# Three full PSUM banks in place of four part-filled ones for the gated product of a conditioned FFN

## The chip, the cores and the metric

The kernel runs on one core of a Trainium2 chip. The metric is the device time in microseconds (us) of one launch: 196.42 us is the median of three runs (195.38 to 196.48). The engines are named as in the profile: PE (TensorE, matrix products, with PEld for its weight loads), ACT (ScalarE), DVE (VectorE), POOL (GpSimd) and SP (SyncE, which issues the DMAs).

## The reference, cut to what matters

The input x has 128 batches of 32 tokens of 256 values. A conditioning layer scales it, a quantised gated FFN with 704 hidden channels follows, and its result is added to x:

```
q_emb = relu(cond @ W3 + b3)                        # 128 x 256
h     = relu(((32*x + sum over tokens of x) * q_emb) @ W2 + b2)
hq    = round(h * 127/max|h|), and its scale        # per token
x1    = hq @ w13[0:704].T,  x3 = hq @ w13[704:1408].T
gated = relu(x1)**2 * x3
inner = gated * rsqrt(mean(gated**2) + 1e-5) * norm_w
out   = x + quantised(inner) @ w2.T
```

The product that the change touches is the line with x1 and x3: per token 256 values against 1408 columns, where the first 704 columns (x1) and the last 704 (x3) are used by different engines.

## The kernel before

The 4096 tokens are 32 tiles of 128. Every engine runs its own list of instructions in order, written by hand as a `step(s)` per tile, with tiles 0 to 3 and the last ones unrolled and a loop between them. Inside a step, different stages serve different tiles: in step s, PE forms the gated product of tile s (`up`), the conditioning product of tile s+3 (`condition`), turns the hidden values of tile s+1 and the gated ones of tile s-2 (`turn_hidden`, `turn_gated`, two and six 128-wide transposes), and forms the last product of tile s-3 (`down`). The engines meet only through semaphores: `done(engine, sem, tile)` makes an engine wait until `sem` counts that tile.

The product `up` is exact to about fp32: the weights are split into a rounded part `w13_hi` and a rest `w13_lo`, the 256 inputs are two blocks of 128, so each block of columns takes 2 x 2 = 4 matmuls that add up in PSUM. PSUM has banks of 512 fp32 columns per partition, and one matmul writes into one bank. Before, x1 lies in `ps_x1`, two banks with 352 columns used in each, and x3 likewise in `ps_x3`: four blocks of 352 columns, 16 matmuls per tile (L429).

What follows a tile's product, in order: ACT forms `r` = relu(x1 * scale) from `ps_x1` (L539), once `x1_ready` is counted, and `rr` = r squared (L542); DVE forms `g` = x3 * scale * rr from `ps_x3` (L581), once `x3_ready` and `rr_ready` are counted; ACT takes the sum of squares `gg` (L562), POOL the rms and a floor from it (L362 to L378), DVE the maximum and the step (L596, L629) and the rounded `gq` (L638); PE turns it (L440), ACT copies it to `iqT` (L528 to L531), PE forms the output (L460) and DVE adds x to it as `y` (L650). In the same DVE step stands `hq`, the rounded hidden values of tile s+2 (L617), which PE turns (L421) and ACT copies as `xqT` (L548) ahead of the product of that tile. PE may overwrite `ps_x1` of the tile before when `r_ready` is counted, and `ps_x3` when `g_ready` is.

In tile 0 the order differs: PE forms the x1 half, then the conditioning product of tile 2, and then the x3 half, whose weights are split later (`w13_split[1]`).

In the last three steps no conditioning product is left, and the output products of tiles 29 and 30 are formed in other banks than `ps_out` (`product_bank`).

Of the kernel before, what the change touches and what calls it, by code (L numbers as in the profile page):

```python
# [37 lines left out]
P = 128  # L38
# [24 lines left out]
def adaln_ffn_kernel(nc, x, x_turned, embed, w_cond, b2, w13, w2, norm_w, out):  # L63
# [5 lines left out]
    REST = H - KH * P  # L69
    TILES = B * N // P  # L70
    PER = P // N
    HB = H // 2
    HALF = P // 2
    BANK = 512
    assert PARTS == 2 and REST == HALF and HB <= BANK and P % N == 0 and TILES % 2 == 0

    x_t = x.rearrange("b n d -> (b n) d").rearrange("(t p) d -> t p d", p=P)
    out_t = out.rearrange("b n d -> (b n) d").rearrange("(t p) d -> t p d", p=P)
# [1 line left out]
    with ExitStack() as ctx:  # L80
        def sb(name, shape, dt=F32):
            return ctx.enter_context(nc.sbuf_tensor(name, shape, dt))

        def psum(name, shape, dt=F32):
            return ctx.enter_context(nc.psum_tensor(name, shape, dt))
# [13 lines left out]
        eps_col = sb("eps_col", [P, 1])  # L99
        floor_col = sb("floor_col", [P, 1])  # L100
        per_qmax = sb("per_qmax", [P, 1])
        w13_raw = sb("w13_raw", [P, PARTS, KD, H])
        w13_hi = sb("w13_hi", [P, PARTS, KD, H], F32R)
        w13_lo = sb("w13_lo", [P, PARTS, KD, H], F32R)
        w2_raw = sb("w2_raw", [P, KH + 1, D])
        w2_hi = sb("w2_hi", [P, KH + 1, D], F32R)
        w2_lo = sb("w2_lo", [P, KH, D], F32R)
# [35 lines left out]
        inv2 = sb("inv2", [P, 4])  # L143


        ps_x1 = psum("ps_x1", [P, 2, BANK])
        ps_x3 = psum("ps_x3", [P, 2, BANK])
        ps_h = psum("ps_h", [P, BANK])
        ps_turn_h = psum("ps_turn_h", [P, 2 * BANK], F16)
        ps_turn_g = psum("ps_turn_g", [P, 2 * BANK], F16)  # L150
# [109 lines left out]
        @block.sync  # L262
        def _(sp):
            def load_in(t):
                done(sp, zT_ready, t.ahead(-2))
                sp.dma_start(xT[:, t.j, :, :, :].rearrange("p k b n -> p (k b n)"), x_turned[bass.ds(t.index, 1), :, :]).then_inc(xT_loaded[t.j], 16)


            sp.dma_start(embed_sb[:], embed).then_inc(embed_loaded, 16)
            load_in(Tile(0, 0))  # L270
            sp.dma_start(w2c_sb[:], w_cond).then_inc(w_cond_loaded, 16)
            sp.dma_start(b2_rows[:], b2.partition_broadcast(P)).then_inc(b2_loaded, 16)
            sp.dma_start(w13_raw[:, 0, :, :], w13[:, 0, :, :]).then_inc(w13_loaded[0], 16)
            load_in(Tile(0, 1))
            sp.dma_start(w13_raw[:, 1, :, :], w13[:, 1, :, :]).then_inc(w13_loaded[1], 16)
# [24 lines left out]
            sp.dma_start(out_t[TILES - 1:TILES, :, :], y[:, slot(last), :]).then_inc(y_stored[last.j], 16)  # L300
            moved(sp, y_stored, last.ahead(-1))
            moved(sp, y_stored, last)

        @block.gpsimd
        def _(pool):
# [10 lines left out]

            def split_up(part, k):
                pool.wait_ge(w13_rounded[part], k + 1)
                pool.tensor_tensor(w13_lo[:, part, k, :], w13_raw[:, part, k, :], w13_hi[:, part, k, :].bitcast(F32),
                                   ALU.subtract).then_inc(w13_split[part], 1)  # L320

            def split_down(first, last):
# [64 lines left out]
        def _(pe):  # L387
# [16 lines left out]
            def condition(t):  # L404

                if t.first_is(0):
                    pe.wait_ge(w_cond_loaded, 16)
                done(pe, zT_ready, t)
                done(pe, hb_ready, t.ahead(-1))
                for k in range(KD):  # L410
                    last = pe.matmul(ps_h[:, 0:D], zT[:, t.j, k, :, :].rearrange("p b n -> p (b n)"), w2c_sb[:, k, :],  # L411
                                     start=(k == 0), stop=(k == KD - 1))
                last.then_inc(h_ready, 1)
# [7 lines left out]
                    last = pe.transpose(turn_h[:, k * P:(k + 1) * P], low[:, k * P:(k + 1) * P, 0], ident[:])  # L421
                last.then_inc(turn_h_ready, 1)

            def up(t, part, bank, ps):

                cols = slice(bank * HB, (bank + 1) * HB)
                parts = [(k, w) for k in range(KD) for w in (w13_hi, w13_lo)]
                for n, (k, w) in enumerate(parts):
                    last = pe.matmul(ps[:, bank, 0:HB], xqT[:, t.j, k, :], w[:, part, k, cols], start=(n == 0), stop=(n == len(parts) - 1))  # L429
                return last  # L430

            def turn_gated(t):
# [30 lines left out]
            def step(s):  # L463
                cond = s.ahead(COND_AHEAD)
                if s.live:
                    for part, ps, emptied, ready in ((0, ps_x1, r_ready, x1_ready), (1, ps_x3, g_ready, x3_ready)):
                        if s.first_is(0):
                            pe.wait_ge(w13_split[part], KD)
                        done(pe, xqT_ready, s)
                        done(pe, emptied, s.ahead(-1))  # L470
                        up(s, part, 0, ps)
                        up(s, part, 1, ps).then_inc(ready, 1)
                        if s.first_is(0) and part == 0:
                            condition(cond.ahead(-1))
                filling = s.live and s.before(DOWN_BEHIND)
                if filling:
                    turn_hidden(s.ahead(TURN_AHEAD))
                if cond.live and not s.first_is(-1):
                    condition(cond)
                if s.ahead(TURN_AHEAD).live and not filling:  # L480
                    turn_hidden(s.ahead(TURN_AHEAD))
                if s.ahead(-TURN_BEHIND).live and not s.first_is(TILES + 1):
                    turn_gated(s.ahead(-TURN_BEHIND))
                if s.ahead(-DOWN_BEHIND).live:
                    down(s.ahead(-DOWN_BEHIND))
                if s.first_is(TILES + 1):
                    turn_gated(s.ahead(-TURN_BEHIND))
# [4 lines left out]
        def _(act):  # L492
# [10 lines left out]
            def round_up(part, k):  # L503
                if k == 0:
                    act.wait_ge(w13_loaded[part], 16)
                act.activation(w13_hi[:, part, k, :], w13_raw[:, part, k, :], ACT.Copy).then_inc(w13_rounded[part], 1)

            def round_down(first, last):
                act.wait_ge(w2_loaded, 16)
# [23 lines left out]
            def step(s):  # L533
                t = s
                if t.live:

                    done(act, x1_ready, t)
                    done(act, inv1_ready, t)
                    act.activation(r[:, t.j, :].rearrange("p (b n) -> p b n", b=2), ps_x1[:, :, 0:HB], ACT.Relu,  # L539
                                   scale=inv1[:, t.j:t.j + 1]).then_inc(r_ready, 1)  # L540
                    done(act, r_ready, t)
                    act.activation(rr[:, t.j, :], r[:, t.j, :], ACT.Square).then_inc(rr_ready, 1)  # L542
# [30 lines left out]
        def _(dve):  # L573
# [3 lines left out]
            def gate(t):  # L577

                done(dve, x3_ready, t)
                done(dve, rr_ready, t)  # L580
                dve.scalar_tensor_tensor(out=g[:, t.j, :].rearrange("p (b n) -> p b n", b=2), in0=ps_x3[:, :, 0:HB],  # L581
                                         scalar=inv1[:, t.j:t.j + 1], in1=rr[:, t.j, :].rearrange("p (b n) -> p b n", b=2),
                                         op0=ALU.mult, op1=ALU.mult).then_inc(g_ready, 1)

            def weigh(t, h_tile):
# [166 lines left out]
```

## Time and profile before

| what | value |
|---|---|
| runs, median (range) | 196.42 us (195.38 to 196.48) |
| profiled execution: span, first to last instruction | 194.3 us (no other time is recorded for it) |
| PE busy | 180.0 us, 93% |
| DVE busy | 164.2 us, 85% |
| ACT busy | 145.7 us, 75% |
| POOL busy | 107.9 us, 56% |
| mean granted TensorE clock | 0.965 |
| matmuls of `up` (L429) | 512 of 352 columns |
| `r` (L539), `g` (L581) | 32 each, 849 ns and 950 ns |

The span is 2.1 us shorter than the median of the runs: the launch's ends lie outside it. Busy shares are means over a start, a long steady part and an end, which have different limits. In rows of the timeline a row begins with its start and its duration in us; `[0.56 <-PE ps_x L429]` says that the engine stood idle 0.56 us before it and what ended the wait. Matmuls are pipelined, so a matmul's own duration is longer than the distance to the next one; the distance of the starts is what each costs PE. The program's buffer numbers are left out, so `ps_x` in a row stands for both `ps_x1` and `ps_x3`.

### The profile page before, as it was taken

The numbers are of one execution on the slowest core, as the hardware profiler recorded it, in microseconds if no ns is written. First come the engines' busy times: TensorE is split into PE (matmuls) and PEld (weight loads), VectorE is DVE, ScalarE is ACT, GpSimd is POOL, SyncE is SP. The second block draws the span as 40 slices with busy tenths as digits, with TensorE's granted clock in tenths as the row PEclk, the third lists the DMA queues.
The fourth block names the chain that finished last, engine by engine and source line by source line (L and its number), as shares of the span: only waits on it lengthen the run. The fifth ranks groups of instructions, "written<-read, shape, count | busy, mean of one in ns | idle before, by whom it ended". The sixth has DMA issues, their size and how long they took to land.

```text
span 194.3 us, 4682 instructions
## 1 busy us (share of the span) xinstructions
PE 180.0 (93%) x1262; PEld 167.3 (86%) x1262; DVE 164.2 (85%) x389; ACT 145.7 (75%) x302; POOL 107.9 (56%) x303
## 2 busy tenths in 40 slices
PE   7348977999999999999999999999999999999983
PEld 4127965899999999999999999999999999999972
DVE  1076689999999999999999999999999999888881
ACT  3155576788888888888888888888888888888851
POOL 2287398666565655566666656565655666222220
PEclk9965897899999999999999999999999999999999
DMA  6953001112232221212222222222131232112203
GB/s 132 310 194 153 27 27 32 56 54 83 70 96 81 66 86 59 79 35 84 77 81 81 81 81 81 81 81 78 57 82 43 79 120 54 54 57 89 74 3 108
DMA packets 14840, 15.87 MB, mean 82 GB/s; under 512 B 1648, under 2 KB 14192, under 8 KB 14832
## 3 DMA queue, kind: packets, MB, share of 16 engines
q1 hardware_dynamic: 14832, 15.77, 26.9%
q8 instruction: 4, 0.07, 0.1%
q14 instruction: 4, 0.03, 0.1%
HBM read 11.57 MB, written 4.19 MB: 81 GB/s over the span
## 4 chain that ended last, share of the span: by engine, by line
PE 77%; DVE 7%; ACT 5%; DMA 4%; issue 3%; POOL 2%; SPq 1%; DVEq 0%; POOLq 0%
PE ps_x L429 36%; PE ps_out L460 19%; PE ps_h L411 15%; PE ps_turn_g L440 5%; DMA xT<-x_turned 4%; DVE g L581 3%; PE ps_turn_h L421 2%; ACT r L539 1%; ACT rr L542 1%; ACT iqT L528 1%; DVE gw L592 1%; DVE gmax L596 1%; ACT gg L562 1%; POOL rms L374 1%; DVE hq L617 0%
## 5 line engine op out<-in xcount | busy, mean ns | idle before, releaser
L429 PE MATMUL ps_x<-w_hi,xqT 128*128 128x352 f32 x256 | 84.2, 330 | 1.7 <-DVE g L581 1.1
L429 PE MATMUL ps_x<-w_lo,xqT 128*128 128x352 f32 x256 | 83.1, 328 | 0.0
L429 PEld LDWEIGHTS ps_x<-w_hi,xqT 128*128 128x128 f32 x256 | 49.3, 193 | 2.5 <-issue 2.2
L429 PEld LDWEIGHTS ps_x<-w_lo,xqT 128*128 128x128 f32 x256 | 49.2, 192 | 0.1
L460 PE MATMUL ps_out<-w_hi,iqT 128*128 128x256 f32 x180 | 46.8, 295 | 0.8 <-ACT iqT L528 0.8
L411 PE MATMUL ps_h<-w2c_sb,zT 128*128 128x256 f32 x128 | 36.1, 408 | 5.7 <-POOL zT L356 5.7
L539 ACT ACTIVATE r<-ps_x,inv 128x704 f32<-128x704 f32 x32 | 27.2, 849 | 15.4 <-PE ps_x L429 15.2
L581 DVE SCALAR_TENSOR_TENSOR g<-ps_x,inv,rr 128x704 f32<-128x704 f32 x32 | 30.4, 950 | 9.6 <-ACT rr L542 8.2
L460 PE MATMUL ps_out<-w_lo,iqT 128*128 128x256 f32 x150 | 37.1, 283 | 0.0
L362 POOL TENSOR_TENSOR var<-ss,eps_col 128x1 f32<-128x1 f32 x32 | 6.3, 196 | 54.8 <-ACT gg L562 54.8
L460 PEld LDWEIGHTS ps_out<-w_hi,iqT 128*128 128x128 f32 x180 | 34.0, 189 | 1.0 <-ACT iqT L528 1.0
L562 ACT ACTIVATE gg<-g 128x704 f32<-128x704 f32 x32 | 25.4, 794 | 9.8 <-DVE g L581 6.9
L411 PEld LDWEIGHTS ps_h<-w2c_sb,zT 128*128 128x128 f32 x128 | 24.6, 203 | 9.0 <-POOL zT L356 4.9
L592 DVE TENSOR_TENSOR gw<-g,normw_rows 128x704 f32<-128x704 f32 x32 | 28.4, 889 | 0.2
L460 PEld LDWEIGHTS ps_out<-w_lo,iqT 128*128 128x128 f32 x150 | 28.3, 189 | 0.0
L356 POOL TENSOR_TENSOR zT<-zT,total_q 128x256 f32<-128x256 f32 x32 | 25.5, 798 | 4.7
L596 DVE TENSOR_REDUCE gmax<-gw 128x1 f32<-128x704 f32 x32 | 28.0, 876 | 0.0
L542 ACT ACTIVATE rr<-r 128x704 f32<-128x704 f32 x32 | 25.3, 791 | 1.0
L348 POOL TENSOR_TENSOR zT<-xT,qemb_n 128x256 f32<-128x256 f32 x32 | 21.1, 660 | 8.5 <-ACT qemb_n L500 3.6
L528 ACT ACTIVATE iqT<-ps_turn_g 128x640 fp32r<-128x640 f16 x32 | 21.9, 686 | 2.2 <-PE ps_turn_g L440 2.2
L638 DVE TENSOR_SCALAR gq<-gw,s 128x704 f32<-128x704 f32 x32 | 21.6, 676 | 1.1
L622 DVE TENSOR_REDUCE total<-xT 128x8 f32<-128x256 f32 x32 | 13.1, 409 | 8.5 <-DMA xT<-x_turned 8.5
(60 smaller groups left out, 245.4 us busy)
## 6 DMA issues: line engine op xcount, KB each, us to landing
xT<-x_turned SPq DMA_DIRECT2D x32, 128.0 KB, 2.1
x_res<-x SPq DMA_DIRECT2D x32, 128.0 KB, 2.2
out<-y SPq DMA_DIRECT2D x32, 128.0 KB, 1.9
w_raw<-w SPq DMA_DIRECT2D x2, 704.0 KB, 7.7
w_raw<-w SPq DMA_DIRECT2D x1, 768.0 KB, 4.5
normw_rows<-norm_w SPq DMA_DIRECT2D x1, 352.0 KB, 5.7
w2c_sb<-w_cond SPq DMA_DIRECT2D x1, 256.0 KB, 4.2
embed_sb<-embed SPq DMA_DIRECT2D x1, 193.0 KB, 2.5
```

Of the source, the lines that this page charges most:

```text
L356: pool.tensor_tensor(zT[:, t.j, :, :, :], zT[:, t.j, :, :, :], total_q[:, t.j, :, :].unsqueeze(3).to_broadcast([P, KD, PER, N]), ALU.add). ...
L411: last = pe.matmul(ps_h[:, 0:D], zT[:, t.j, k, :, :].rearrange("p b n -> p (b n)"), w2c_sb[:, k, :], start=(k == 0), stop=(k == KD - 1))
L429: last = pe.matmul(ps[:, bank, 0:HB], xqT[:, t.j, k, :], w[:, part, k, cols], start=(n == 0), stop=(n == len(parts) - 1))
L460: last = pe.matmul(ps[:, 0:D], iqT[:, t.j, k, :], w[:, k, :], start=(n == 0), stop=(n == len(parts) - 1))
L528: act.activation(iqT[:, t.j, 0:KH, :].rearrange("p k n -> p (k n)"), turn_g[:, 0:KH * P], ACT.Copy, bias=-HALF_BIAS).then_inc(iqT_ready, 1)
L539: act.activation(r[:, t.j, :].rearrange("p (b n) -> p b n", b=2), ps_x1[:, :, 0:HB], ACT.Relu, scale=inv1[:, t.j:t.j + 1]).then_inc(r_read ...
L542: act.activation(rr[:, t.j, :], r[:, t.j, :], ACT.Square).then_inc(rr_ready, 1)
L562: act.activation(gg[:, t.j, :], g[:, t.j, :], ACT.Square, scale=H ** -0.5, accum_out=ss[:, t.j:t.j + 1]).then_inc(ss_ready, 1)
L581: dve.scalar_tensor_tensor(out=g[:, t.j, :].rearrange("p (b n) -> p b n", b=2), in0=ps_x3[:, :, 0:HB], scalar=inv1[:, t.j:t.j + 1], in1=rr ...
L592: dve.tensor_tensor(gw[:, t.j, :], g[:, t.j, :], normw_rows[:], ALU.mult).then_inc(gw_ready, 1)
L596: dve.tensor_reduce(gmax[:, t.j:t.j + 1], gw[:, t.j, :], AX.X, ALU.max, apply_absolute_value=True).then_inc(gmax_ready, 1)
L638: dve.tensor_scalar(gq[:, t.j, 0:H], gw[:, t.j, :], s2[:, col], MAGIC, ALU.mult, ALU.add).then_inc(gq_ready, 1)
```

## The change

The two PSUM tensors become one of three banks, `ps_x`, with the 1408 columns side by side: x1 in columns 0 to 703 and x3 in 704 to 1407. The product is formed in three blocks, of 512, 512 and 384 columns, so 12 matmuls per tile. The middle bank holds the last 192 columns of x1 and the first 320 of x3. `x1_ready` is counted after the second block and `x3_ready` after the third. PE waits for `r_ready` of the tile before ahead of the first block and for `g_ready` ahead of the second. In tile 0 the conditioning product of tile 2 follows the first block, and the second waits for both splits. The weights lie as [128, 2, 1408] in SBUF, so that a block can reach over both halves; each half's load now fills two runs of 704 floats per partition, where it was one of 1408. ACT and DVE read 704 neighbouring columns instead of two rows of 352.

```diff
-        w13_hi = sb("w13_hi", [P, PARTS, KD, H], F32R)
+        w13_hi = sb("w13_hi", [P, KD, PARTS * H], F32R)
...
-        ps_x1 = psum("ps_x1", [P, 2, BANK])
-        ps_x3 = psum("ps_x3", [P, 2, BANK])
+        ps_x = psum("ps_x", [P, 3 * BANK])
+        ps_x1, ps_x3 = ps_x[:, 0:H], ps_x[:, H:2 * H]
...
-            sp.dma_start(w13_raw[:, 0, :, :], w13[:, 0, :, :]).then_inc(w13_loaded[0], 16)
+            sp.dma_start(w13_raw[:, :, half(0)], w13[:, 0, :, :]).then_inc(w13_loaded[0], 16)
...
-            def up(t, part, bank, ps):
+            def up(t, bank):
 
-                cols = slice(bank * HB, (bank + 1) * HB)
+                cols = slice(bank * BANK, min((bank + 1) * BANK, PARTS * H))
                 parts = [(k, w) for k in range(KD) for w in (w13_hi, w13_lo)]
                 for n, (k, w) in enumerate(parts):
-                    last = pe.matmul(ps[:, bank, 0:HB], xqT[:, t.j, k, :], w[:, part, k, cols], start=(n == 0), stop=(n == len(parts) - 1))
+                    last = pe.matmul(ps_x[:, cols], xqT[:, t.j, k, :], w[:, k, cols], start=(n == 0), stop=(n == len(parts) - 1))
                 return last
...
                 if s.live:
-                    for part, ps, emptied, ready in ((0, ps_x1, r_ready, x1_ready), (1, ps_x3, g_ready, x3_ready)):
-                        if s.first_is(0):
-                            pe.wait_ge(w13_split[part], KD)
-                        done(pe, xqT_ready, s)
-                        done(pe, emptied, s.ahead(-1))
-                        up(s, part, 0, ps)
-                        up(s, part, 1, ps).then_inc(ready, 1)
-                        if s.first_is(0) and part == 0:
-                            condition(cond.ahead(-1))
+                    if s.first_is(0):
+                        pe.wait_ge(w13_split[0], KD)
+                    done(pe, xqT_ready, s)
+                    done(pe, r_ready, s.ahead(-1))
+                    up(s, 0)
+                    if s.first_is(0):
+                        condition(cond.ahead(-1))
+                        pe.wait_ge(w13_split[1], KD)
+                    done(pe, g_ready, s.ahead(-1))
+                    up(s, 1).then_inc(x1_ready, 1)
+                    up(s, 2).then_inc(x3_ready, 1)
...
-                    act.activation(r[:, t.j, :].rearrange("p (b n) -> p b n", b=2), ps_x1[:, :, 0:HB], ACT.Relu,
+                    act.activation(r[:, t.j, :], ps_x1, ACT.Relu,
                                    scale=inv1[:, t.j:t.j + 1]).then_inc(r_ready, 1)
```

PE's list, before, where tile 0's x1 half ends (line 411 is the conditioning product of tile 2):

```order
L429 MATMUL ps_x1<-w13_hi,xqT 128x352
L429 MATMUL ps_x1<-w13_lo,xqT 128x352
L411 MATMUL ps_h<-w2c_sb,zT 128x256 [waits hb_ready,zT_ready]
L411 MATMUL ps_h<-w2c_sb,zT 128x256
L429 MATMUL ps_x3<-w13_hi,xqT 128x352 [waits xqT_ready,w13_split1]
L429 MATMUL ps_x3<-w13_lo,xqT 128x352
```

The same place of PE's list after the change (415 is the conditioning product now, 433 the product `up`):

```order
L433 MATMUL ps_x<-w13_hi,xqT 128x512
L433 MATMUL ps_x<-w13_lo,xqT 128x512
L415 MATMUL ps_h<-w2c_sb,zT 128x256 [waits hb_ready,zT_ready]
L415 MATMUL ps_h<-w2c_sb,zT 128x256
L433 MATMUL ps_x<-w13_hi,xqT 128x512 [waits w13_split1]
L433 MATMUL ps_x<-w13_lo,xqT 128x512
L433 MATMUL ps_x<-w13_hi,xqT 128x512
L433 MATMUL ps_x<-w13_lo,xqT 128x512
L433 MATMUL ps_x<-w13_hi,xqT 128x384
```

The conditioning product of tile 2 stood behind the whole x1 half; now the last 192 columns of x1 are formed behind it, and `x1_ready` of tile 0 with them.

PE's list inside tile 1, as in every later tile, before, around the step from x1 to x3:

```order
L429 MATMUL ps_x1<-w13_lo,xqT 128x352
L429 MATMUL ps_x1<-w13_hi,xqT 128x352
L429 MATMUL ps_x1<-w13_lo,xqT 128x352
L429 MATMUL ps_x3<-w13_hi,xqT 128x352 [waits g_ready,xqT_ready]
L429 MATMUL ps_x3<-w13_lo,xqT 128x352
```

And after the change, from the end of the first block to the start of the third:

```order
L433 MATMUL ps_x<-w13_lo,xqT 128x512
L433 MATMUL ps_x<-w13_hi,xqT 128x512 [waits g_ready]
L433 MATMUL ps_x<-w13_lo,xqT 128x512
L433 MATMUL ps_x<-w13_hi,xqT 128x512
L433 MATMUL ps_x<-w13_lo,xqT 128x512
L433 MATMUL ps_x<-w13_hi,xqT 128x384
```

The wait for `g` of the tile before stood ahead of the 9th of 16 matmuls and stands ahead of the 5th of 12; x1 is complete after the 8th in both.

## Rows read from the trace of the kernel before

**Rows 1.** Page, part 1: engine, busy us (share of span), instructions.

```profile
PE 180.0 (93%) x1262; PEld 167.3 (86%) x1262; DVE 164.2 (85%) x389; ACT 145.7 (75%) x302; POOL 107.9 (56%) x303
```

**Rows 2.** Chain that ended last, in time order: start us, us, piece.

```profile
40.57 2.58 PE ps_x L429 x16
...
166.36 2.56 PE ps_x L429 x16
```

**Rows 3.** Timeline of PE, tiles 28 and 29: start us, us, instruction.

```profile
166.20 0.32 PE L429 MATMUL ps_x<-w_hi,xqT 128*128 128x352 f32 x1
...
168.76 1.03 PE L411 MATMUL ps_h<-w2c_sb,zT 128*128 128x256 f32 x4
...
170.24 0.28 PE L460 MATMUL ps_out<-w_lo,iqT 128*128 128x256 f32 x1
...
171.44 0.32 PE L429 MATMUL ps_x<-w_hi,xqT 128*128 128x352 f32 x1
```

**Rows 4.** Timeline of all engines around a tile in the steady part.

```profile
104.80 0.85 ACT L539 ACTIVATE r<-ps_x,inv 128x704 f32<-128x704 f32 x1 [0.56 <-PE ps_x L429]
...
105.13 0.28 DVE L617 TENSOR_SCALAR hq<-hs 128x256 f32<-128x256 f32 x1
...
106.58 0.95 DVE L581 SCALAR_TENSOR_TENSOR g<-ps_x,inv,rr 128x704 f32<-128x704 f32 x1 [0.31 <-ACT rr L542]
106.74 0.28 PE L421 MATMUL ps_turn_h<-ident,hq 128*128 128x128 f16 x2
```

**Rows 5.** Busy time by stretch (engines' us, instructions, PEclk, DMA share, GB/s).

```profile
60.00:160.00 100.00, 100.00 (x748) 96.29 (x746) 93.69 (x230) 82.56 (x173) 60.39 (x171) 1.00 0.26 77
```

**Rows 6.** Timeline of all engines in tile 0.

```profile
15.60 0.50 PE L429 MATMUL ps_x<-w_lo,xqT 128*128 128x352 f32 x1
...
16.39 1.32 POOL L356 TENSOR_TENSOR zT<-zT,total_q 128x256 f32<-128x256 f32 x1
...
17.36 0.50 PE L429 MATMUL ps_x<-w_lo,xqT 128*128 128x352 f32 x1
...
17.76 2.08 PE L411 MATMUL ps_h<-w2c_sb,zT 128*128 128x256 f32 x4
17.95 0.85 ACT L539 ACTIVATE r<-ps_x,inv 128x704 f32<-128x704 f32 x1 [1.84 <-PE ps_x L429]
...
18.83 0.79 ACT L542 ACTIVATE rr<-r 128x704 f32<-128x704 f32 x1
...
19.93 0.49 PE L429 MATMUL ps_x<-w_lo,xqT 128*128 128x352 f32 x1
...
21.91 0.95 DVE L581 SCALAR_TENSOR_TENSOR g<-ps_x,inv,rr 128x704 f32<-128x704 f32 x1 [1.41 <-PE ps_x L429]
```

**Rows 7.** Chain that ended last, in time order, from tile 0 to tile 3.

```profile
21.91 0.95 DVE g L581
...
34.36 0.95 DVE g L581
...
38.59 0.28 PE ps_turn_h L421 x2
```

**Rows 8.** The same chain, from tile 29 to the end.

```profile
171.60 1.30 PE ps_x L429 x8
...
172.92 0.86 ACT r L539
...
182.32 0.86 ACT r L539
...
191.60 0.48 DVE y L650
```

**Rows 9.** Busy time by stretch, columns as in Rows 5.

```profile
28.00:32.00 4.00, 1.88 (x11) 1.33 (x9) 4.00 (x10) 2.54 (x6) 3.24 (x10) 0.95 0.13 33
32.00:36.00 4.00, 3.91 (x19) 3.37 (x20) 3.90 (x8) 1.43 (x3) 3.12 (x5) 0.62 0.03 8
```

**Rows 10.** Page, part 3: queue, packets, MB, share of 16 engines.

```profile
q1 hardware_dynamic: 14832, 15.77, 26.9%
```

More of the change, by code:

```diff
@@ L71, in adaln_ffn_kernel @@
     PER = P // N
-    HB = H // 2
     HALF = P // 2
     BANK = 512
-    assert PARTS == 2 and REST == HALF and HB <= BANK and P % N == 0 and TILES % 2 == 0
+    assert PARTS == 2 and REST == HALF and 2 * BANK < PARTS * H <= 3 * BANK and P % N == 0 and TILES % 2 == 0
     x_t = x.rearrange("b n d -> (b n) d").rearrange("(t p) d -> t p d", p=P)
@@ L101, in adaln_ffn_kernel @@
         per_qmax = sb("per_qmax", [P, 1])
-        w13_raw = sb("w13_raw", [P, PARTS, KD, H])
-        w13_hi = sb("w13_hi", [P, PARTS, KD, H], F32R)
-        w13_lo = sb("w13_lo", [P, PARTS, KD, H], F32R)
+        w13_raw = sb("w13_raw", [P, KD, PARTS * H])
+        w13_hi = sb("w13_hi", [P, KD, PARTS * H], F32R)
+        w13_lo = sb("w13_lo", [P, KD, PARTS * H], F32R)
         w2_raw = sb("w2_raw", [P, KH + 1, D])
@@ L240, in moved, with half @@
                 engine.wait_ge(sems[tile.j], (tile.i + (tile.c // 2 + 1)) * 16)
+        def half(part):
+            return slice(part * H, (part + 1) * H)
         def product_bank(t):
-            return ps_x1[:, 0, :] if t.first_is(TILES - 3) else ps_h[:, :] if t.first_is(TILES - 2) else ps_out[:, :]
+            return ps_x[:, 0:BANK] if t.first_is(TILES - 3) else ps_h[:, :] if t.first_is(TILES - 2) else ps_out[:, :]
         def slot(t):
@@ L272, in _ @@
             sp.dma_start(b2_rows[:], b2.partition_broadcast(P)).then_inc(b2_loaded, 16)
-            sp.dma_start(w13_raw[:, 0, :, :], w13[:, 0, :, :]).then_inc(w13_loaded[0], 16)
+            sp.dma_start(w13_raw[:, :, half(0)], w13[:, 0, :, :]).then_inc(w13_loaded[0], 16)
             load_in(Tile(0, 1))
-            sp.dma_start(w13_raw[:, 1, :, :], w13[:, 1, :, :]).then_inc(w13_loaded[1], 16)
+            sp.dma_start(w13_raw[:, :, half(1)], w13[:, 1, :, :]).then_inc(w13_loaded[1], 16)
             load_in(Tile(0, 2))
@@ L318, in split_up @@
                 pool.wait_ge(w13_rounded[part], k + 1)
-                pool.tensor_tensor(w13_lo[:, part, k, :], w13_raw[:, part, k, :], w13_hi[:, part, k, :].bitcast(F32),
+                pool.tensor_tensor(w13_lo[:, k, half(part)], w13_raw[:, k, half(part)], w13_hi[:, k, half(part)].bitcast(F32),
                                    ALU.subtract).then_inc(w13_split[part], 1)
@@ L505, in round_up @@
                     act.wait_ge(w13_loaded[part], 16)
-                act.activation(w13_hi[:, part, k, :], w13_raw[:, part, k, :], ACT.Copy).then_inc(w13_rounded[part], 1)
+                act.activation(w13_hi[:, k, half(part)], w13_raw[:, k, half(part)], ACT.Copy).then_inc(w13_rounded[part], 1)
             def round_down(first, last):
@@ L580, in gate @@
                 done(dve, rr_ready, t)
-                dve.scalar_tensor_tensor(out=g[:, t.j, :].rearrange("p (b n) -> p b n", b=2), in0=ps_x3[:, :, 0:HB],
-                                         scalar=inv1[:, t.j:t.j + 1], in1=rr[:, t.j, :].rearrange("p (b n) -> p b n", b=2),
+                dve.scalar_tensor_tensor(out=g[:, t.j, :], in0=ps_x3,
+                                         scalar=inv1[:, t.j:t.j + 1], in1=rr[:, t.j, :],
                                          op0=ALU.mult, op1=ALU.mult).then_inc(g_ready, 1)
@@ L657, in split_up @@
                 dve.wait_ge(w13_rounded[part], k + 1)
-                dve.tensor_tensor(w13_lo[:, part, k, :], w13_raw[:, part, k, :], w13_hi[:, part, k, :].bitcast(F32), ALU.subtract).then_inc(w13_split[part], 1)
+                dve.tensor_tensor(w13_lo[:, k, half(part)], w13_raw[:, k, half(part)], w13_hi[:, k, half(part)].bitcast(F32), ALU.subtract).then_inc(w13_split[part], 1)
             def split_down_rest():
```

## The prediction, made before the changed kernel was run

> **What bounds the kernel now.** I read the page's busy shares first: PE is busy 180.0 of 194.3 us, 93% [rows 1]. A mean over start, steady part and end does not say what one edit is worth, so I read the chain of waits next, in order of time. From 40.57 us to 166.36 us it is PE alone: the 16 matmuls of `up` come once per tile, 25 times (tiles 4 to 28), with the first and the last of them in [rows 2]. Start and end look different. From tile 0's `g` at 21.91 us the chain runs through DVE, ACT and POOL until PE is let go at 38.59 us by `hq` [rows 7]; and from the x1 half of tile 29 it leaves PE at 172.92 us and stays with ACT, DVE and POOL until `y` at 191.60 us [rows 8]. So there are three places with three prices: the steady part pays for PE time, the start for the time of tile 0's `g`, the end for the time at which x1 of the last tiles is complete.
>
> **Step 1, fewer and wider matmuls.** In the steady part PE never waits, so the distance of starts is the cost. Sixteen matmuls of 352 columns lie between 166.20 and 168.76 us, 0.160 us each, and ten of 256 columns between 170.24 and 171.44 us, 0.120 us each [rows 3]. The 96 columns between them cost 40 ns, 0.417 ns a column, which is 2.4 GHz; what is left, 160 - 147 = 13.3 ns, is the same for both widths, so it is a price per matmul. By that, 512 columns cost 226.7 ns and 384 cost 173.3 ns, and a tile 8 x 226.7 + 4 x 173.3 = 2.507 us instead of 2.560: four matmuls fewer, 53 ns less. Over the 25 tiles of the chain this is **-1.33 us**. No row shows a 512-wide matmul of this type. One bound is that the fixed part is gone in wide matmuls: at the lower clock in tile 0, six starts of 352 columns take 17.36 - 15.60 = 1.76 us, 293 ns each, exactly 352 columns at 1.2 GHz with no fixed part [rows 6]. Then a tile costs 8 x 213.3 + 4 x 160.0 = 2.347 us, 213 ns less, 5.33 us over 25 tiles. The other bound is that the price goes with the columns (160/352 of a ns each): no gain. I take 13.3 ns, since two widths at the same clock agree on it.
>
> The Trainium skill ("TensorE: Matmul & The Clock Gate", section "Wait — 56ns, not 53.3ns?") states a fixed cost per matmul that appears only at 2.4 GHz and is the same at 128 and 512 columns, of about 2.5 ns. The rows here agree on the form, hidden at 1.2 GHz and equal for two widths, but not on the size, 13.3 ns [rows 3, 6]. By the page's figure four matmuls fewer would give 10 ns a tile, 0.25 us in all, and the sum below would end at 198.3 us.
>
> **Step 2, x1 is complete later in every tile.** `x1_ready` followed 8 matmuls of 160 ns, 1.280 us; now it follows 8 of 226.7 ns, 1.813 us: **0.533 us later** after the product's start. In the steady part this costs nothing, and the cover is this. ACT waited 0.56 us for x1 and DVE 0.31 us for `rr` [rows 4], so `r`, `rr`, `g` and all that follows on these engines move back together by 0.53 us against PE. What PE takes from them soonest is `hq`: it ended at 105.41 us and PE turned it at 106.74, 1.33 us later [rows 4]; after the move 0.75 us are left. DVE, the fullest of them, is busy 93.69 of 100 us [rows 5], 4.91 us of a tile's 5.24 (166.20 to 171.44 [rows 3]), and still fits into 5.19. `g` of the tile before, for which PE now waits ahead of its second block, ends at 107.53 + 0.53 = 108.06 us; `r` starts 1.48 us after the product's start (172.92 - 171.44 [rows 3, 8]), so this tile's product began at 103.32, the next begins at 108.56 and its second block 0.91 us later. If these covers went, PE would wait for `hq` first.
>
> **Step 3, tile 0.** Here the order of work changes, at the lower clock. Before, x1's 8 matmuls end and `r` starts at 17.95 us, 0.59 us after the last one's start at 17.36 (0.293 of streaming and 0.30 until ACT starts) [rows 6]. Now the first block is 4 x 427 ns (512 columns at 1.2 GHz), over at about 17.0 us, 0.6 us earlier than the 8 matmuls; but the conditioning product of tile 2 behind it cannot start earlier than before, at 17.76, because `zT` from POOL ends at 17.71 [rows 6]. It is over when the x3 half's first matmul starts, 0.293 before 19.93, at 19.64 us. Only then come the last 192 columns of x1: four matmuls of 427 ns, the last from 20.92 to 21.35, `r` 0.30 later at 21.65 instead of 17.95. `rr` follows 0.88 us after `r` (18.83 - 17.95), and `g` 0.90 us after that (0.79 for `rr` and 0.11 of passing on, an estimate from the same step at 104 us: `g` starts 1.78 us after `r` [rows 4]), at 23.43 instead of 21.91 us. Before, `g` waited for x3; now it waits for `rr`: **+1.52 us**. It is on the path: the chain from `g` of tile 0 to 38.59 us consists of DVE's, ACT's and POOL's work behind it, with `g` of tile 2 at 34.36 us DVE-bound [rows 7], so all of it moves. Bounds: 0, if something in that chain has slack that the chain of waits hides; and 1.52 plus what a longer stay at the lower clock costs (a rival below).
>
> **Step 4, the end.** From tile 29 on the chain starts with x1's half, 1.30 us of PE to 172.90, and then never returns to PE's queue: `r` of tile 29, and through `r` of tile 31 at 182.32 to `y` [rows 8]. The 0.533 us of step 2 have no cover here: **+0.53 us**. Tiles 30 and 31 have later x1s too, but run beside the later chain; at the most another 0.53.
>
> **Step 5, the rest.** The load of each weight half fills two runs per partition, 128 more packets. All 14832 packets took 26.9% of 16 engines' 194.3 us [rows 10], 56 ns each, so at most 128 x 56 / 16 = 0.45 us for the first half, and 0 if bytes alone count, which stay the same. I take **+0.1**, near the lower end, since the mean packet already carries a kilobyte. The reads of 704 neighbouring columns in place of 2 x 352 I cost at nothing: the same elements; a change of a few ns in `r` or `g` is covered in the steady part as in step 2. PE loses four weight loads a tile, which run beside matmuls.
>
> **Sum.** -1.33 + 1.52 + 0.53 + 0.1 = +0.82 us. The profiled span is 194.3 us, 2.1 us below the median of the runs; I take what lies around it as unchanged, so 196.42 + 0.82 = **197.2 us**, 0.4% slower. A measurement of this kernel can tell about 1%, 2.0 us, from no change, so the forecast is: the same.
>
> **The rivals.**
> - *Wide matmuls lose the fixed part altogether* (bound of step 1): -5.33 instead of -1.33, **193.2 us**. For it: the 293 ns at 1.2 GHz. Against it: the equal 13.3 ns at two widths. It decides from a gain of 165 ns a tile (2.15 + 1.96 = 4.1 us over 25). 0.11.
> - *The start absorbs tile 0's delay* (step 3 at 0): **195.7 us**. For it: in the old order ACT waited 1.84 us and DVE 1.41 us in tile 0 [rows 6]. Against it: rows 7. 0.14.
> - *The lower clock stays on through tile 3's product; slower.* PE's granted clock was 0.95 in 28 to 32 us and 0.62 in 32 to 36, so it fell to 1.2 GHz for about 3.4 us near 31.6, after PE had been busy 1.88 of 4 us [rows 9], and rose again just before tile 3's product. The change adds gaps for PE in these first tiles, since it still waits for the delayed `hq` and `g`. If the clock rises as much as 3.4 us later against the work, PE streams half as many columns in that time, 1.7 us lost, of which little is covered: about 1.5 us, **198.7 us**. It decides if the rise comes after tile 3's product has begun. 0.13.
> - *No gain from width* (the other bound of step 1): 197.2 + 1.33 = **198.6 us**. Against it: per column 256 columns cost 0.469 ns and 352 cost 0.455 [rows 3]. 0.08. The rule of the Trainium skill's page "TensorE: Matmul & The Clock Gate" weighed in step 1 leads close to this case, to 198.3 us.
> - The forecast keeps 0.54. That the change does not do what it says has no case: the instruction lists show 12 matmuls a tile.
>
> **How the numbers follow.** The likeliest case gives 197.2. The range takes in the cases from 195.7 to 198.7 with half a us below for the spread of the runs and part of the fixed-part rival: 195.2 to 198.8; outside are the 193.2 case and a little above. Faster by over 1% (below 194.5): the first rival, 0.10. Slower by over 1% (above 198.4): most of the last two, 0.15. Within 1%: 0.75.
>
> **What would show it.** Right: starts of `up` 227 and 173 ns apart, 12 per tile, and a steady period of 5.19 us instead of 5.24; `r` 2.0 us after the product's start; in tile 0 `g` near 23.4 us, waiting for `rr`; PE's last wait for `hq` near 40.1 instead of 38.59; from `r` of tile 29 to the end the same 21.4 us as now. Wrong: a period near 5.03 (rival one) or 5.24 (rival four), tile 0's `g` near 22, or a granted clock below 1 in 36 to 40 us.

## The result and the profile after

The changed kernel takes **198.56 us** (median of six runs, 198.30 to 198.96) against 196.29 us (six runs, 195.38 to 196.48) for the kernel before in the same comparison. The ratio is 1.0139, interval [1.0112, 1.0167]: **slower by 1.4%**. The forecast was 197.2 us and "the same"; the time lies within the range of 195.2 to 198.8, but it is a loss that the runs tell from no change. The profiled execution has a span of 196.5 us, 2.2 more than before.

The page's busy shares, which answer to [rows 1] (engine, busy us, share of the span, instructions):

```profile
PE 179.0 (91%) x1134; PEld 153.4 (78%) x1134; DVE 163.9 (83%) x389; ACT 142.4 (72%) x302; POOL 107.6 (55%) x303
```

There are 128 matmuls fewer, four per tile, and PE's busy time fell by only 1.0 us. The timeline of PE around tile 28 (start us, duration us, instruction) answers to [rows 3]:

```profile
167.69 0.39 PE L433 MATMUL ps_x<-w_hi,xqT 128*128 128x512 f32 x1
...
169.56 0.34 PE L433 MATMUL ps_x<-w_hi,xqT 128*128 128x384 f32 x1
...
170.26 1.03 PE L415 MATMUL ps_h<-w2c_sb,zT 128*128 128x256 f32 x4
...
172.94 0.39 PE L433 MATMUL ps_x<-w_hi,xqT 128*128 128x512 f32 x1
```

Eight matmuls of 512 columns take 169.56 - 167.69 = 1.87 us, 0.234 each, and four of 384 take 0.70, 0.175 each. The tile's product costs 2.57 us where it cost 2.56, and the period is 172.94 - 167.69 = 5.25 us where it was 5.24. Four matmuls fewer per tile have saved nothing.

Tile 0 on all engines, which answers to [rows 6] (a row's bracket is the idle time before it and what ended it):

```profile
16.64 1.32 POOL L360 TENSOR_TENSOR zT<-zT,total_q 128x256 f32<-128x256 f32 x1
...
18.01 2.07 PE L415 MATMUL ps_h<-w2c_sb,zT 128*128 128x256 f32 x4 [0.54 <-POOL zT L360]
...
20.74 0.52 PE L433 MATMUL ps_x<-w_hi,xqT 128*128 128x512 f32 x1
...
21.10 0.39 PE L433 MATMUL ps_x<-w_lo,xqT 128*128 128x512 f32 x1
...
21.33 0.34 PE L433 MATMUL ps_x<-w_hi,xqT 128*128 128x384 f32 x1
...
21.53 0.85 ACT L545 ACTIVATE r<-ps_x,inv 128x704 f32<-128x704 f32 x1 [5.17 <-PE ps_x L433]
...
23.31 0.95 DVE L587 SCALAR_TENSOR_TENSOR g<-ps_x,inv,rr 128x704 f32<-128x704 f32 x1 [2.55 <-ACT rr L548]
```

`r` starts behind the conditioning product and the four matmuls of the middle bank, 3.6 us later than before, and `g`, which waited for x3 before, now waits for `rr` and starts at 23.31 us where it was 21.91.

A tile in the steady part, which answers to [rows 4]:

```profile
106.79 0.85 ACT L545 ACTIVATE r<-ps_x,inv 128x704 f32<-128x704 f32 x1 [0.58 <-PE ps_x L433]
107.09 0.28 DVE L623 TENSOR_SCALAR hq<-hs 128x256 f32<-128x256 f32 x1
...
108.16 0.28 PE L425 MATMUL ps_turn_h<-ident,hq 128*128 128x128 f16 x2
...
108.57 0.95 DVE L587 SCALAR_TENSOR_TENSOR g<-ps_x,inv,rr 128x704 f32<-128x704 f32 x1 [0.34 <-ACT rr L548]
```

`hq` ends at 107.37 and PE turns it at 108.16: 0.79 us of slack are left of 1.33. `r` and `g` last as long as they did (0.85 and 0.95 us).

The chain that ended last, in order of time (start us, us, piece), which answers to [rows 7, 8]:

```profile
39.94 0.29 PE ps_turn_h L425 x2
...
173.10 1.88 PE ps_x L433 x8
...
175.00 0.86 ACT r L545
...
193.83 0.48 DVE y L656
```

And the busy time by stretch (stretch; us; PE, PEld, DVE, ACT, POOL with their instructions; granted clock, DMA share, GB/s), which answers to [rows 5, 9]:

```profile
28.00:32.00 4.00, 2.81 (x12) 1.73 (x11) 3.93 (x7) 2.55 (x7) 3.40 (x6) 1.00 0.00 0
32.00:36.00 4.00, 3.21 (x20) 2.16 (x18) 3.90 (x10) 2.31 (x4) 3.71 (x9) 1.00 0.15 39
60.00:160.00 100.00, 100.00 (x669) 89.40 (x668) 93.33 (x230) 80.26 (x172) 60.44 (x173) 1.00 0.25 76
```

The granted clock is 1.00 in both stretches where it was 0.95 and 0.62 before, and PE is still busy without a gap in the steady part.

Where the 2.2 us of span are, step by step along the chain:

| piece of the chain | before, us | after, us | difference | predicted |
|---|---|---|---|---|
| start: PE let go by `hq` of tile 4 | 38.59 | 39.94 | +1.35 | +1.62 (steps 3 and 5) |
| steady part, 25 tiles | 5.24 a tile | 5.247 a tile | +0.15 | -1.33 (step 1) |
| tile 29: product's start to `r` | 1.48 | 2.06 | +0.58 | +0.53 (step 4) |
| `r` of tile 29 to the end | 21.38 | 21.50 | +0.12 | 0 to 0.53 (step 4) |

The steady period is (169.75 - 64.82)/20 = 5.247 us between `r` of tiles 8 and 28, against (167.68 - 62.88)/20 = 5.240 before; the +0.15 is what the other pieces leave of 172.92 to 175.00.

### The profile page after: what moved, and what is told of

It reads as the page before. It is cut to its first block, busy times and chain, and to the rows that moved or that the text cites. A ratio compares the mean times of both kernels' runs of the same rounds, so it can differ in the third digit from the quotient of the medians.

```text
span 196.5 us, 4394 instructions
## 1 busy us (share of the span) xinstructions
PE 179.0 (91%) x1134; PEld 153.4 (78%) x1134; DVE 163.9 (83%) x389; ACT 142.4 (72%) x302; POOL 107.6 (55%) x303
## 2 busy tenths in 40 slices
DMA packets 15095, 15.85 MB, mean 81 GB/s; under 512 B 1648, under 2 KB 14192, under 8 KB 15088
## 3 DMA queue, kind: packets, MB, share of 16 engines
q1 hardware_dynamic: 15088, 15.77, 26.5%
## 4 chain that ended last, share of the span: by engine, by line
PE 75%; DVE 8%; POOL 4%; DMA 4%; ACT 4%; issue 3%; SPq 1%; DVEq 0%; POOLq 0%
PE ps_x L433 35%; PE ps_out L464 20%; PE ps_h L415 14%; PE ps_turn_g L444 5%; DMA xT<-x_turned 4%; DVE g L587 2%; PE ps_turn_h L425 2%; ACT r L545 1%; ACT rr L548 1%; POOL zT L360 1%; DVE gw L598 1%; POOL total_q L357 1%; DVE gmax L602 1%; POOL rms L378 1%; ACT gg L568 1%
## 5 line engine op out<-in xcount | busy, mean ns | idle before, releaser
L433 PE MATMUL ps_x<-w_hi,xqT 128*128 128x512 f32 (+1 forms) x192 | 74.1, 386 | 3.2 <-DVE g L587 1.8
L433 PE MATMUL ps_x<-w_lo,xqT 128*128 128x512 f32 (+1 forms) x192 | 72.9, 380 | 0.0
L433 PEld LDWEIGHTS ps_x<-w_hi,xqT 128*128 128x128 f32 x192 | 36.6, 190 | 10.9 <-DVE g L587 2.7
L415 PE MATMUL ps_h<-w2c_sb,zT 128*128 128x256 f32 x128 | 35.2, 399 | 6.7 <-POOL zT L360 6.7
L433 PEld LDWEIGHTS ps_x<-w_lo,xqT 128*128 128x128 f32 x192 | 36.6, 191 | 5.9
```

The source lines that it names most:

```text
L433: last = pe.matmul(ps_x[:, cols], xqT[:, t.j, k, :], w[:, k, cols], start=(n == 0), stop=(n == len(parts) - 1))
```

## The experiments

The theory after the result: the steady part gained nothing, since a matmul's price grows with its columns and has hardly a fixed part; all of the loss is the late x1, at the start (through the order in tile 0) and at the end. The rivals: wide matmuls do save their fixed part when PE is undisturbed, and something in the loop takes it back; or the loss at the start is the clock's. Ratios are against the kernel before as it ran beside each group: its medians were 195.72 us (experiments 1 to 4), 195.46 (5 to 8) and 195.42 (9).

**1. The price by width, alone.** Behind the last product of the changed kernel, groups of 16 matmuls of each width with nothing else running; the kernel's time is longer by them and says nothing.

```diff
...
+            for width in (512, 480, 448, 416, 384, 352, 320, 288, 256, 192, 128):
+                for _ in range(4):
+                    for n, (k, w) in enumerate([(k, w) for k in range(KD) for w in (w13_hi, w13_lo)]):
+                        pe.matmul(ps_x[:, BANK:BANK + width], xqT[:, 1, k, :], w[:, k, 0:width], start=(n == 0), stop=(n == 3))
+            for n in range(16):
+                pe.matmul(ps_x[:, BANK:2 * BANK], ident[:], zeros[:], start=True, stop=True)
...
```

> The changed kernel with about 270 more matmuls behind PE's last product, when the other engines are nearly idle: groups of 16 (hi and lo weights in turn, one bank, as in the gated product) that are 512, 480, 448, 416, 384, 352, 320, 288, 256, 192 and 128 columns wide, then f16 ones of 512 and 256 columns, and 16 with one and the same weights and columns. Only the distances of their starts are read. Theory of the prediction (a fixed 13.3 ns per matmul, and something special to the middle or to full banks that makes 512 columns 233 ns in the changed kernel): 480, 448 and 416 columns at 213, 200 and 187 ns, and a jump at 512. Rival 1 (from some width on the extra price goes with the columns, about 0.456 ns each, and 256 columns have another bound): 480, 448, 416, 384 at 219, 204, 190, 175 ns, no jump, 352 at 160, 320 at 146. Rival 2 (the other engines' traffic slows PE in the loop): 512 at 227 ns or less here.

The timeline of PE, first matmul of each group (the price is the distance to the next group's first row, over 16):

```profile
194.99 0.40 PE L503 MATMUL ps_x<-w_hi,xqT 128*128 128x512 f32 x1
...
198.72 0.38 PE L503 MATMUL ps_x<-w_hi,xqT 128*128 128x480 f32 x1
...
202.23 0.37 PE L503 MATMUL ps_x<-w_hi,xqT 128*128 128x448 f32 x1
...
205.51 0.35 PE L503 MATMUL ps_x<-w_hi,xqT 128*128 128x416 f32 x1
...
208.59 0.34 PE L503 MATMUL ps_x<-w_hi,xqT 128*128 128x384 f32 x1
...
211.42 0.33 PE L503 MATMUL ps_x<-w_hi,xqT 128*128 128x352 f32 x1
...
214.02 0.31 PE L503 MATMUL ps_x<-w_hi,xqT 128*128 128x320 f32 x1
...
216.37 0.29 PE L503 MATMUL ps_x<-w_hi,xqT 128*128 128x288 f32 x1
...
218.48 0.28 PE L503 MATMUL ps_x<-w_hi,xqT 128*128 128x256 f32 x1
...
220.39 0.25 PE L503 MATMUL ps_x<-w_hi,xqT 128*128 128x192 f32 x1
...
222.15 0.24 PE L503 MATMUL ps_x<-w_hi,xqT 128*128 128x128 f32 x1
...
223.91 3.63 PE L505 MATMUL ps_x<-zeros,ident 128*128 128x512 f16 x16
```

| columns | 512 | 480 | 448 | 416 | 384 | 352 | 320 | 288 | 256 | 192 | 128 |
|---|---|---|---|---|---|---|---|---|---|---|---|
| ns | 233.1 | 219.4 | 205.0 | 192.5 | 176.9 | 162.5 | 146.9 | 131.9 | 119.4 | 110.0 | 110.0 |
| over columns / 2.4 GHz | 19.8 | 19.4 | 18.3 | 19.2 | 16.9 | 15.8 | 13.5 | 11.9 | 12.7 | | |

At all nine widths from 256 up a column costs 0.455 to 0.466 ns. What lies over the columns' time at 2.4 GHz is 12 to 13 ns at 256 and 288 and 20 ns at 512, so it is no fixed price; 512 columns cost the same here (233.1 ns) as in the loop (234), so other engines take nothing back either. There is no step at a full bank: the price goes smoothly from 480 to 512. What makes it grow is not settled. With fp16 operands it does not show: the next group starts at 227.38, so 16 fp16 matmuls of 512 columns took 3.47 us, 216.9 ns each. These multiply zeros, though, so the type and the values of the operands are not told apart. Two more groups end the run: 16 fp16 matmuls of 256 columns start 109.2 ns apart, and 16 of fp32r with 384 columns and one and the same weights start 176.7 ns apart behind the first, as with two weights in turn (176.9). The Trainium skill ("TensorE: Matmul & The Clock Gate", section "Wait — 56ns, not 53.3ns?") gives 215.7 ns for a warm matmul of 512 columns; the fp16 row agrees within 1.2 ns, the fp32r rows lie 17 ns above it. The prediction's sum by that rule, 198.3 us, comes near the measured 198.56 all the same, though its price does not fit fp32r: by it, too, next to nothing is saved per matmul.

**2. The conditioning product of tile 2 behind the middle block** (changed kernel, tile 0 alone).

```diff
                     if s.first_is(0):
-                        condition(cond.ahead(-1))
                         pe.wait_ge(w13_split[1], KD)
                     done(pe, g_ready, s.ahead(-1))
                     up(s, 1).then_inc(x1_ready, 1)
+                    if s.first_is(0):
+                        condition(cond.ahead(-1))
                     up(s, 2).then_inc(x3_ready, 1)
```

> The changed kernel with one thing moved back: in tile 0 the conditioning product of tile 2 stands behind the second block, as before it stood behind the whole x1 half. Theory (tile 0's late x1 delays the whole start by 1.35 us): x1 of tile 0 is complete near 18.9 us instead of 21.5, g waits for x3 and starts near 22.1 instead of 23.3, and the time falls by 1.0 to 1.2 us, to about 197.4. Rival (the start has slack elsewhere, and the time is lost in the steady part or at the end): no change, 198.5. Rival (the conditioning product of tile 2, now 0.9 us later, becomes what the start waits for): little change or slower.

196.89 us, ratio 1.0066 [1.0048, 1.0084], where the change as it was had 1.0139. Timeline of tile 0:

```profile
18.96 0.85 ACT L546 ACTIVATE r<-ps_x,inv 128x704 f32<-128x704 f32 x1 [3.25 <-PE ps_x L433]
...
20.74 0.95 DVE L588 SCALAR_TENSOR_TENSOR g<-ps_x,inv,rr 128x704 f32<-128x704 f32 x1 [0.29 <-ACT rr L549]
```

`r` starts 2.57 us earlier, DVE's wait falls from 2.55 to 0.29 us, and 0.0073 of the ratio, 1.4 us, is gone. The profiled execution was the shortest of nine (195.76 us): its product began 0.64 us earlier than in the changed kernel's profile (14.79 for 15.43), and its granted clock was 0.66 in place of 0.50 from 16 to 20 us. So its absolute times flatter the edit; the ratio is over all nine runs.

**3. The same order in the four banks.** The kernel before, with the conditioning product of tile 2 between the two blocks of x1 in tile 0; no width changes.

```diff
                         up(s, part, 0, ps)
-                        up(s, part, 1, ps).then_inc(ready, 1)
                         if s.first_is(0) and part == 0:
                             condition(cond.ahead(-1))
+                        up(s, part, 1, ps).then_inc(ready, 1)
```

> The kernel before, with four banks and 352-wide blocks, and one thing of the change alone: in tile 0 the conditioning product of tile 2 stands between the two blocks of x1. Theory (order in tile 0 is what costs at the start): r starts near 21.1 us instead of 17.95, g near 22.9 instead of 21.9, and the time rises by about 1.0 us, to 197.3. Rival: no change, 196.3.

197.27 us, ratio 1.0089 [1.0054, 1.0124]. Timeline of tile 0:

```profile
21.35 0.85 ACT L539 ACTIVATE r<-ps_x,inv 128x704 f32<-128x704 f32 x1 [4.94 <-PE ps_x L429]
...
23.14 0.95 DVE L581 SCALAR_TENSOR_TENSOR g<-ps_x,inv,rr 128x704 f32<-128x704 f32 x1 [2.33 <-ACT rr L542]
```

These are the changed kernel's two rows within 0.23 us, waits included, in 352-column blocks, and PE is let go at 39.78 us (39.94). The order alone gives the loss at the start.

**4. The same lateness in the four banks.** The kernel before, with x1 counted as ready one block later (0.64 us) from tile 4 on.

```diff
-                        up(s, part, 0, ps)
-                        up(s, part, 1, ps).then_inc(ready, 1)
+                        late = not isinstance(s.i, int) or s.index >= 4
+                        first = up(s, part, 0, ps)
+                        if late and part == 1:
+                            first.then_inc(x1_ready, 1)
+                        second = up(s, part, 1, ps)
+                        if not late or part == 1:
+                            second.then_inc(ready, 1)
```

> The kernel before, where from tile 4 on x1_ready is counted one block of 352 later than x1 is complete (0.64 us later), and nothing else is changed. Theory (a later x1 costs nothing in the steady part and its whole delay at the end): the steady period stays 5.24 us, the end is 0.64 to 0.85 us longer, about 197.0. Rival (the later x1 also stretches the steady part): a period above 5.24, and several us more over 25 tiles. Rival (the end has slack): 196.3.

196.74 us, ratio 1.0056 [1.0033, 1.0079], 0.6 to 1.5 us. Timeline, product and `r` of tile 29:

```profile
171.23 0.32 PE L429 MATMUL ps_x<-w_hi,xqT 128*128 128x352 f32 x1
...
173.35 0.85 ACT L544 ACTIVATE r<-ps_x,inv 128x704 f32<-128x704 f32 x1 [0.57 <-PE ps_x L429]
```

The steady period is 5.24 us as before, `r` of tile 29 starts 2.12 us after its product (1.48 before, +0.64), and from it to the end are 21.55 us (21.38, +0.17). So lateness of x1 costs nothing in 25 steady tiles and its whole amount once at the end, with a little more for the tiles behind.

**5. The narrow block first.** The changed kernel with the 1408 columns at the end of the three banks: blocks of 384, 512 and 512, x1 complete after 896 columns in place of 1024.

```diff
-        ps_x1, ps_x3 = ps_x[:, 0:H], ps_x[:, H:2 * H]
+        LEAD = 3 * BANK - PARTS * H
+        ps_x1, ps_x3 = ps_x[:, LEAD:LEAD + H], ps_x[:, LEAD + H:LEAD + 2 * H]
...
-                cols = slice(bank * BANK, min((bank + 1) * BANK, PARTS * H))
+                place = slice(max(bank * BANK, LEAD), (bank + 1) * BANK)
+                cols = slice(place.start - LEAD, place.stop - LEAD)
...
```

> The changed kernel with its 1408 columns pushed to the end of the three banks, so that the blocks are 384, 512 and 512 columns wide and x1 is complete after 896 columns instead of 1024; tile 0's order as in the changed kernel. Theory (the end pays for the time at which x1 is complete; the price of a block goes with its columns): r starts 1.83 us after the product's start instead of 2.06, the steady period stays 5.25 us, the end is 0.23 us shorter or up to 0.4 where two tiles count, and the time is about 0.3 us below the changed kernel. Rival (the middle bank, shared by the halves, is what costs): no change against the changed kernel.

198.28 us, ratio 1.0143 [1.0115, 1.0172]. Timeline, product and `r` of tile 29:

```profile
173.25 0.34 PE L435 MATMUL ps_x<-w_hi,xqT 128*128 128x384 f32 x1
...
175.08 0.85 ACT L547 ACTIVATE r<-ps_x,inv 128x704 f32<-128x704 f32 x1 [0.58 <-PE ps_x L435]
```

`r` follows after 1.83 us in place of 2.06, and the rest of the end is 21.32 us in place of 21.50: 0.4 us by the trace. The changed kernel, run beside it (experiment 7), had 1.0162; the intervals overlap, so the runs leave it open whether this is faster.

**6. The three wide blocks in the loop only.** Tiles 4 to 25 as changed; tiles 0 to 3 and 26 to 31 with four blocks of 352 in four banks and the order of before. The weights lie as in the changed kernel.

```diff
+        def wide(t):
+            return not isinstance(t.i, int)
...
-                cols = slice(bank * BANK, min((bank + 1) * BANK, PARTS * H))
+                if wide(t):
+                    cols = place = slice(bank * BANK, min((bank + 1) * BANK, PARTS * H))
+                else:
+                    cols, place = slice(bank * HB, (bank + 1) * HB), slice(bank * BANK, bank * BANK + HB)
...
```

> Three blocks of 512, 512 and 384 in tiles 4 to 25 alone; tiles 0 to 3 and 26 to 31 are formed as in the kernel before, in four blocks of 352, with its order in tile 0. Theory (the steady part gains nothing from width, the losses are the start and the end): within 0.2 us of the kernel before, with a period of 5.247 us in the loop and 5.240 after it; ratio 1.001. Theory of the prediction (13.3 ns saved per matmul): 1.2 us faster, ratio 0.994. Rival (the steady part itself loses, by the late x1 or by the shared bank): ratio 1.005 or more.

195.81 us, ratio 1.0016 [0.9997, 1.0035]. Timeline of PE in the loop:

```profile
102.48 0.39 PE L444 MATMUL ps_x<-w_hi,xqT 128*128 128x512 f32 x1
...
104.34 0.34 PE L444 MATMUL ps_x<-w_hi,xqT 128*128 128x384 f32 x1
```

Eight wide matmuls in 1.86 us, as in the changed kernel. The wide blocks by themselves neither gain nor lose: the 0.6% that step 1 promised lies outside the interval, and so does a loss like the changed kernel's.

**7. The changed kernel once more,** beside experiments 5, 6 and 8.

```diff
 (no edit)
```

> The changed kernel once more, on the same chip as the others of this call, so that they can be compared with it directly: 2.2 us slower than the kernel before, ratio 1.011 to 1.014.

198.71 us, ratio 1.0162 [1.0128, 1.0195]. In this profile `g` of tile 0 starts at 23.61 and PE is let go at 40.36 us, 0.3 and 0.4 us later than in the first one, and the granted clock from 20 to 24 us is 0.50 where it was 0.88; from `r` of tile 29 to the end are 21.47 us (21.50).

**8. PE kept busy ahead of tile 0.** The kernel before, with 24 fp16 matmuls of zeros in PE's waits of the first steps; their result is overwritten.

```diff
+                for tile, fillers in ((-2, 17), (-1, 4), (0, 3)):
+                    if s.first_is(tile):
+                        for _ in range(fillers):
+                            pe.matmul(ps_x3[:, 1, :], zeros[:, 0:P], zeros[:], start=True, stop=True)
```

> The kernel before with 24 idle f16 matmuls of 512 columns put into PE's waits ahead of tile 0 (17 behind the first conditioning product, 4 behind the second, 3 ahead of tile 0's product; their results are not used). Theory (tile 0 is expensive because PE forms it at 1.2 GHz, and g of tile 0 starts the chain of the start): the granted clock stays 1.0 through 12 to 20 us, x1 and x3 of tile 0 take 1.28 us each, the conditioning product of tile 2 still waits for zT until 17.7, g of tile 0 starts near 20.1 us instead of 21.9, and the time falls by about 1.5 us, ratio 0.992. Rival (the chain behind g has another start, zT or hq): ratio 1.0.

193.64 us, ratio **0.9906** [0.9879, 0.9933]: faster than both kernels. Busy time by stretch, columns as above, of the kernel before:

```profile
12.00:16.00 4.00, 3.11 (x9) 2.27 (x10) 3.02 (x6) 2.54 (x5) 3.07 (x4) 0.50 0.64 217
16.00:20.00 4.00, 4.00 (x13) 3.29 (x12) 1.69 (x5) 1.74 (x3) 3.22 (x8) 0.50 0.14 50
```

and of this one:

```profile
12.00:16.00 4.00, 3.41 (x18) 2.20 (x19) 3.33 (x9) 2.46 (x5) 3.54 (x4) 1.00 0.64 209
16.00:20.00 4.00, 3.94 (x22) 3.20 (x22) 2.99 (x7) 2.65 (x5) 3.58 (x8) 1.00 0.22 74
```

The granted clock is 1.00 (2.4 GHz) where it was 0.50 (1.2 GHz), `g` of tile 0 starts at 19.40 in place of 21.91 us, and PE is let go at 36.09 in place of 38.59.

**9. The same fillers in the changed kernel.** If the start's loss were the clock's, it would go here.

```diff
+                for tile, fillers in ((-2, 17), (-1, 4), (0, 3)):
+                    if s.first_is(tile):
+                        for _ in range(fillers):
+                            pe.matmul(ps_x[:, 2 * BANK:3 * BANK], zeros[:, 0:P], zeros[:], start=True, stop=True)
```

> The changed kernel with the same 24 idle matmuls ahead of tile 0 as in filled_start. Theory (the start's loss is the order in tile 0, in which x1 is complete only behind the conditioning product, and not the clock): with the granted clock at 1.0, r of tile 0 starts near 19.0 us and g near 20.8, 1.4 us later than the 19.40 of filled_start, and the time is about 2.2 us above filled_start's 193.64, near 195.8. Rival (the loss came from tile 0's matmuls at 1.2 GHz): most of the start's loss vanishes, near 194.5.

195.96 us, ratio 1.0021 [0.9996, 1.0046]. Timeline of tile 0:

```profile
18.93 0.85 ACT L549 ACTIVATE r<-ps_x,inv 128x704 f32<-128x704 f32 x1 [2.85 <-PE ps_x L433]
...
20.71 0.95 DVE L591 SCALAR_TENSOR_TENSOR g<-ps_x,inv,rr 128x704 f32<-128x704 f32 x1 [2.17 <-ACT rr L552]
```

With the clock at 1.00 throughout in both, `g` is still 20.71 - 19.40 = 1.31 us later than in experiment 8, PE is let go 37.36 - 36.09 = 1.27 us later, and the spans differ by 193.9 - 191.7 = 2.2 us, as they did without fillers. The start's loss is the order in tile 0, whether tile 0 is formed at 1.2 or at 2.4 GHz.

## Why the prediction was wrong, point by point

**Step 1 failed: -1.33 us predicted for fewer and wider matmuls, +0.15 measured.** It read 160 ns at 352 columns and 120 ns at 256 as 13.3 ns plus 0.417 ns a column, and stretched that line to 512. Experiment 1 has about 0.45 ns a column over the whole reach ((233.1 - 131.9)/224 = 0.452 from 288 to 512): 512 columns cost 233 ns, not 226.7, and nothing worth saving is left per matmul. The two widths were 96 columns apart and from two different products, and that their slope of 0.417 is the clock's was taken for a confirmation; it was a coincidence. A difference of 2.5 ns in the 352-column price (162.5 alone, 160.0 in the loop) already turns it into (162.5 - 119.4)/96 = 0.449. The step itself had named the other reading, a price that goes with the columns; that rival, "no gain from width", gave 198.6 us and is the case that occurred, with a chance of 0.08. Experiment 6 confirms it in time: 1.0016 for the wide blocks alone.

**Step 2 held.** Lateness of x1 has cover in the steady part: the slack of `hq` is 0.79 us (0.75 predicted), PE never waits there, and experiment 4 delays x1 by 0.64 us without moving the period.

**Step 3 held in its path; that its times came within 0.12 us is partly luck.** `r` of tile 0 was predicted at 21.65 us and came at 21.53, `g` at 23.43 and 23.31, waiting for `rr`, with the conditioning product behind `zT` between the blocks. That product started 0.25 us later than assumed (18.01 for 17.76), but the clock rose while the middle block was formed: its last two matmuls, from 20.74 and 21.10 us, took 0.36 and 0.23 us and not 0.427 each. Where the clock stayed at 1.2 GHz (experiment 7), `g` came at 23.61. Experiments 2, 3 and 9 show that it is the order and that it reaches the end of the kernel. The rival that the start absorbs it is out: in all eleven profiles, in either order, PE is let go 16.63 to 16.75 us after `g` of tile 0, so whatever delays that `g` is passed on whole.

**Step 4 held in its cost, but not in all of its path.** It measured +0.58 for the +0.53, and +0.12 of the "at most another 0.53" for tiles 30 and 31. The chain does come back to PE, which the step excluded: in both kernels for tile 31's last transposes and output product (before, from 188.69 us), and in the changed one also for the x1 of tile 31, for which ACT now waits. `r` of tile 31 before and after:

```profile
182.32 0.85 ACT L539 ACTIVATE r<-ps_x,inv 128x704 f32<-128x704 f32 x1
...
184.57 0.85 ACT L545 ACTIVATE r<-ps_x,inv 128x704 f32<-128x704 f32 x1 [0.20 <-PE ps_x L433]
```

From `r` of tile 29 to that of tile 31 it is 9.57 us where it was 9.40, and the rest is 0.05 us shorter; tile 30 is covered (4.70 us in both). In experiment 5, with x1 complete earlier, the wait is gone.

**Step 5 is not told apart.** The load has its 128 packets more per half (15088 in all, where it was 14832), and the halves land 7.9 us after issue (7.7). The first product starts 0.26 us later (15.43 for 15.17), but in experiments 8, 4 and 3, which have the old layout of the weights, it started at 15.26, 15.37 and 15.48, and in experiment 2, with the new one, at 14.79. The shift is no more than what profiles of one layout differ by.

**The clock rival did not occur,** though the time that it gave, 198.7 us, is as near as that of "no gain". The trace separates them: the clock is 1.00 from 28 to 36 us, higher than before, and the period is 5.25. The drop that it built on, 0.62 from 32 to 36 us, cost the kernel before nothing on the chain either: there, too, PE is let go 16.68 us after `g` of tile 0.

The sum with the measured step 1 would have been 196.42 + 0.15 + 1.62 + 0.53 = 198.7 us; that is so near because the start came 0.27 us under its terms and the end 0.17 above. What the medians show is 2.27 us on 196.29; the ratio's interval allows 2.2 to 3.3. What moves between executions is the start: PE is let go at 39.94 and 40.36 us in two profiles of the changed kernel, with a granted clock of 0.88 and 0.50 from 20 to 24 us, and at 38.59 and 37.68 us in two (before, and experiment 6) whose start has the old order, with 0.83 and 1.00.

The parts measured alone add up: order 1.0089, late x1 1.0056 (with 0.64 in place of 0.53 us), wide blocks 1.0016, together 1.016 beside 1.0139 and 1.0162 for the whole change.

## What to carry to other kernels

A fixed price per instruction needs more than two widths, close together and from different products: measure the width that the change will use, alone, before counting on fewer and wider instructions. When two consumers' results share a bank, the first consumer waits for work of the second; in the steady part of this pipeline, which PE bounds, that cost nothing, but the drain paid it in full, so price the ends of a pipeline first. When a product is cut into other blocks, go through every place where other work stood between the old blocks: here that one place cost 1.35 us, as much as the steady part was meant to gain (1.33).

## What the runs showed of the hardware

- A matmul with fp32r operands costs 0.455 to 0.466 ns a column at 2.4 GHz from 256 to 512 columns, 12 to 20 ns over the columns' own time, and 110 ns at both 192 and 128 columns. For that floor the Trainium skill ("TensorE: Matmul & The Clock Gate", section "LDWEIGHTS (loading the stationary operand)") gives the time of a weight load in ns as its columns over 1.2; for 128 columns that is, as an estimate, 106.7 ns. The 110 ns that these rows show at two widths lie 3 ns above it, and no run here tells what the floor is made of.
- Idle fp16 matmuls in the waits of PE ahead of tile 0 left the granted clock at 1.00 from 12 to 20 us, where it had been 0.50, and were worth 1.8 us (0.9906), more than the 1.33 us that step 1 was meant to gain.
- Reads of 704 neighbouring columns over a bank's border cost the same as two rows of 352: `r` 848 ns (849 before), `g` 950 ns (950).
